# Routing of the last 512 tokens: all four tiles at the end of the retrieval stage instead of two there and two among the steps of the skills stage

### Which function is being tuned?

```python
q = (xn @ w_q.T).reshape(b, t, H, 2, DK)
sim1 = jnp.einsum('bthd,hkd->bthk', q[..., 0, :], keys[:, :, 0, :])
sim2 = jnp.einsum('bthd,hkd->bthk', q[..., 1, :], keys[:, :, 1, :])
s1, i1 = jax.lax.top_k(sim1, K)
s2, i2 = jax.lax.top_k(sim2, K)
all_idx = (i1[..., :, None] * NKEYS + i2[..., None, :]).reshape(b, t, H, K * K)
all_sc = (s1[..., :, None] + s2[..., None, :]).reshape(b, t, H, K * K)
fs, pk = jax.lax.top_k(all_sc, K)
fi = jnp.take_along_axis(all_idx, pk, axis=-1)
wd = expert_down[fi]
wu = expert_up[fi]
hidden = jax.nn.gelu(jnp.einsum('btd,bthkd->bthk', xn, wd), approximate=False)
hidden = hidden * jax.nn.relu(fs)
return jnp.einsum('bthk,bthkd->btd', hidden, wu)
...
# layer 2's skills: two chosen skills and a shared one, each
g = jnp.einsum('bsh,hi->bsi', x, gate_w)
u = jnp.einsum('bsh,hi->bsi', x, up_w)
return jnp.einsum('bsi,ih->bsh', jax.nn.gelu(g, approximate=True) * u, down_w)
```

### What does the change do?

`peer` now forms the scores of all four tiles (the third tile's before the last two of its last 64 products, the fourth's behind them) and routes all four; the last addition of the block's output stays behind the second tile. In `skills` the routing, its buffers, its scores and the waits on them are gone. Tile sizes, fetches, ring and steps stay as they are.

```diff
@@ peer, TensorE
                     if c == 1 and j == 0:
                         late_scores(1)
+                    if c == 1 and j == NJ - 2:
+                        late_scores(2)
                     mm = pe.matmul(ps_o[:, c, :], up[:, j, c * P:(c + 1) * P], hg[1][:, j, :], start=(j == 0), stop=(j == NJ - 1))
             mm.then_inc(o_ready, 1)
+            late_scores(3)
@@ peer, VectorE
             add_out(NPB - 2)
-            for t in range(2):
+            for t in range(3):
                 for _ in pick(NPB, t, late=True):
                     pass
-            add_out(NPB - 1)
+                if t == 1:
+                    add_out(NPB - 1)
+            for _ in pick(NPB, 3, late=True):
+                pass
@@ skills, VectorE
-            def pick(t):
...
-            picks = itertools.chain(pick(2), pick(3))
             dve.wait_ge(block3_step, after["xt_kept"])
             product(0)
...
                     product(i + 1)
-                    next(picks, None)
@@ skills, SyncE
             sp.wait_ge(block3_step, after["xt_kept"])
-            sp.wait_ge(sim_read, 2)
             sp.dma_start(g.x[:, :, at3], a["x"][:, :, at3]).then_inc(early, 16)
@@ skills, GpSimd
                 t, k0 = n // (SLOTS // RROWS), n % (SLOTS // RROWS) * RROWS
-                if t >= 2 and k0 == 0:
-                    pool.wait_ge(vstep, marks["eid", t])
                 pool.wait_ge(vstep, marks["used", n - NRING])
@@ skills, TensorE
-            def scores(t):
...
                     if q == 1:
-                        pe.wait_ge(sim_read, 2)
+                        pe.wait_ge(block3_step, after["xt_kept"])
...
-                if j == 1:
-                    scores(2)
-                if j == 16:
-                    scores(3)
```

More of the change, by code:

```diff
@@ L6 @@
-import itertools
 from contextlib import ExitStack
@@ L1079, in skills @@
         w2 = [ws[:, 4 * i:4 * i + 4, :].rearrange("p f (h d) -> p (f h) d", d=D) for i in range(2)]
[L1081 to L1092, removed]
         dots = sb("dots", [P, 2, RROWS])
@@ L1122, in skills @@
         d_ready, y_done = sem("d_ready"), sem("y_done")
-        sim_ready, sim_read, vstep = sem("sim_ready"), sem("sim_read"), sem("vstep")
+        vstep = sem("vstep")
         mul_done, act_done = sem("mul_done"), sem("act_done")
```

### What did one profiled run look like?

How to read it: one execution, slowest core, us unless ns; L and a number is a source line. 1 busy time by engine, 2 the same in 40 slices (tenths; PEclk the granted TensorE clock), 3 DMA queues, 4 the chain that set the end, 5 groups by cost and what they waited for, 6 DMA issues and landing times. The chain is left out here.

```text
span 1786.1 us, 27146 instructions
## 1 busy us (share of the span) xinstructions
PE 1605.8 (90%) x10778; PEld 952.8 (53%) x10778; DVE 1157.3 (65%) x3304; ACT 436.4 (24%) x671; POOL 474.6 (27%) x361
## 2 busy tenths in 40 slices
PE   7988699999999977988889789966989997988998
PEld 3447578888888854433334334422444583447443
DVE  1549797769687444787866667278623985146776
ACT  2332112021111001333333233110114775132100
POOL 0003215042325040556566653064000000004000
PEclk9999999999999988999999989987999998998999
DMA  9900000000000153655567644101310270000000
GB/s 360 193 6 1 2 1 9 1 9 8 3 8 3 31 181 107 216 154 167 173 226 237 195 141 126 75 0 70 118 59 0 77 240 1 6 1 1 12 12 24
DMA packets 79105, 145.48 MB, mean 81 GB/s; under 512 B 41354, under 2 KB 49666, under 8 KB 76418
## 3 DMA queue, kind: packets, MB, share of 16 engines
q1 hardware_dynamic: 58498, 76.61, 13.1%
q0 software_dynamic: 20480, 67.13, 12.6%
HBM read 137.42 MB, written 10.49 MB: 83 GB/s over the span
## 5 line engine op out<-in xcount | busy, mean ns | idle before, releaser
L514 PE MATMUL peer_ps_h<-all_x,layer_down 128*128 128x256 f32 x768 | 178.3, 385 | 0.7 <-issue 0.7
L650 POOL TENSOR_TENSOR peer_bm<-peer_bm,peer_slots 128x512 f32<-128x512 f32 x36 | 109.0, 3029 | 245.3 <-DVE peer_bm L746 245.3
L1418 PE MATMUL skills_acc<-skills_hid,skills_w 128*128 128x512 f32 x256 | 128.0, 625 | 32.1 <-DVE skills_hid L1151 20.1
L1485 ACT ACTIVATE skills_act_g<-skills_ps_g 128x512 f32<-128x512 f32 x96 | 57.2, 597 | 401.4 <-PE skills_ps_g L1471 290.4
L514 PEld LDWEIGHTS peer_ps_h<-all_x,layer_down 128*128 128x128 f32 x768 | 143.0, 191 | 21.9 <-issue 2.8
L553 PE MATMUL peer_ps_o<-peer_hg,layer_up 128*128 128x256 f32 x640 | 142.3, 380 | 0.5 <-DVE peer_hg L778 0.5
L553 PEld LDWEIGHTS peer_ps_o<-peer_hg,layer_up 128*128 128x128 f32 x640 | 120.5, 190 | 20.6 <-issue 3.3
L595 ACT ACTIVATE peer_hg<-peer_ps_h 128x512 f32<-128x512 f32 x96 | 57.3, 597 | 275.3 <-PE peer_ps_h L514 275.3
L1471 PE MATMUL skills_ps_g<-all_x,skills_w 128*128 128x512 f32 x256 | 121.2, 596 | 0.0
L1471 PE MATMUL skills_ps_u<-all_x,skills_w 128*128 128x512 f32 x256 | 120.3, 592 | 0.0
L1418 PE MATMUL skills_acc<-skills_hid,four_skill 128*128 128x512 f32 x128 | 69.5, 670 | 48.3 <-DVE skills_hid L1151 48.3
(11 more groups left out here) (413 smaller groups left out, 2808.4 us busy)
## 6 DMA issues: line engine op xcount, KB each, us to landing
four_ring<-in_l_w SPq DMA_DIRECT2D x8, 1024.0 KB, 4.9
quant_w<-in_l_w SPq DMA_DIRECT2D x32, 256.0 KB, 4.5
all_early<-in_l_w SPq DMA_DIRECT2D x26, 256.0 KB, 3.8
four_skill<-in_skills SPq DMA_DIRECT2D x2, 3072.0 KB, 9.8
skills_w<-in_skills SPq DMA_DIRECT2D x2, 3072.0 KB
layer_down<-in_down SPq DMA_DIRECT2D x1, 4096.0 KB, 25.7
layer_up<-in_up SPq DMA_DIRECT2D x1, 4096.0 KB, 35.8
expert_rows<-in_up SPq DMA_DIRECT2D x1, 4096.0 KB, 41.4
```

Of the source, the lines that this page charges most:

```text
L514: mm = pe.matmul(ps_h[group % 2][:, r, :], down[:, c, j * P:(j + 1) * P], g.x[:, c, bass.ds(i * PB, PB)], start=(c == 0), stop=(c == C - 1))
L650: pool.tensor_tensor(bm[c % RING][:], bm[c % RING][:], slots[half][:, 2, c * PAIRS:(c + 1) * PAIRS].unsqueeze(2).to_broadcast([P, PAIRS, WJ]),
L1418: mm = pe.matmul(acc[q % 2][c][:], w_down[s][:, m, c * P:(c + 1) * P], hid[j % 4][:], start=(s == 0 and m == 0), stop=(s == 2 and m == M2 ...
L1485: act.activation(act_g[j % 2][:], ps_g[j % 2][:], ACT.Gelu_apprx_tanh).then_inc(gelu_done, 1)
```

### How fast was the old version?

| | |
|---|---|
| time, median of 3 runs | 1787.87 us (1785.62 to 1789.15) |
| profiled execution | 1787.8 us, span 1786.1 us |
| mean granted TensorE clock | 0.95 |
| PE (TensorE matmul) busy | 1605.8 us, 90% |
| PEld (weight load) busy | 952.8 us, 53% |
| DVE (VectorE) busy | 1157.3 us, 65% |
| ACT (ScalarE) busy | 436.4 us, 24% |
| POOL (GpSimd) busy | 474.6 us, 27% |

### What was expected?

The prediction took VectorE alone to set the end of retrieval and the skills steps to wait for gathered rows. It summed 1787.9 + 33 (retrieval) + 1 (clock) - 7 (skills give-back) = 1815 us, range 1802 to 1824.

### Faster or slower?

Slower: a run takes 1.5% more time than it did.

The changed kernel takes 1816.59 us (median of 9 runs, 1810.82 to 1821.82), beside 1788.51 us for the kernel before (10 runs, 1784.78 to 1795.24). The ratio is 1.0154, with a 95% interval of 1.0133 to 1.0175: slower by 1.5%. The profiled execution took 1820.0 us, span 1818.3 us.

What follows compares the result with a forecast made beforehand.

Steps and rivals of the forecast that it cites:

- The term for the end of retrieval: End of the retrieval stage: two added VectorE routings (30.0 us) plus a 2.8 us later addition end it about 33 us later.
- a wait of 2.8 us of the block's last addition for TensorE: End of retrieval: third tile's scores fall into TensorE's last products, so the addition waits until about 643.4 instead of 640.6.
- The term for the clock: End of retrieval: TensorE idles during the added routings, which may cost another 1 us in clock.
- The term for what the steps give back: Skills steps 0 to 28: of 30 us VectorE and 7.2 us TensorE work removed, 7 us is allowed as gain.
- The rival: Skills stage: VectorE's share binds the first 28 steps, all 30 + 7 us return, 1784 us; only faster 0.05, same 0.06 given.
- the routing hid in the time in which the steps wait for the gathered rows: Skills steps: 6.4 us a step with routing, 6.5 us without, so routing hid in waits for rows whose fetches are unchanged.

### Why was the prediction right, and where its reason was not?

The forecast was 1815 us, the sum of 33 us more at the end of the retrieval stage, 1 us for the clock and 7 us given back by the skills stage; 1816.59 us were measured. The large term and its mechanism held. The reason for the small give-back did not, and in the trace the later terms came out otherwise: 29.8 us more at the first step of the skills stage, 6.4 us more again up to step 64, 4.0 us less behind it. That the total hit within 2 us has some luck in it.

**The main cause.** The change moves two routings of 15 us each on VectorE from a place where TensorE had other work to one where it has almost none. At the end of the retrieval stage TensorE's products are done, the next stage starts only when VectorE is through, and so the stage ends later by the two routings: the next stage began at 671.9 us instead of 642.2, and the first step of the skills stage at 739.5 instead of 709.7 us. With the routing added there and also kept among the steps the kernel took 1.0153 times the time before (1.0110 to 1.0195), the same as the whole change (1.0154). The added part alone thus makes a slowdown of this size.

**The term for the end of retrieval**, 33 us, held: two routings in full, and a wait of 2.8 us of the block's last addition for TensorE. A routing was read as 15.0 us from the trace before, and took 671.23 - 656.28 = 15.0 us in the changed kernel too. Both kernels have the second tile's scores as a common point; in the changed one they begin 2.2 us sooner (619.52 against 621.67). Counted from there the next stage begins 671.88 - 619.52 = 52.4 us later after the change and 642.20 - 621.67 = 20.5 us later before it: 31.8 us more. The added wait of the block's addition was (640.47 - 619.52) - (640.58 - 621.67) = 2.0 us.

**The term for the clock**, 1 us, is not to be seen. TensorE idled for most of 30 us and the granted clock fell to 0.50:

```profile
645.00:650.00 5.00, 3.25 (x4) 1.51 (x5) 4.71 (x40) 0.00 (x0) 0.00 (x0) 0.50 0.00 0
...
660.00:665.00 5.00, 0.00 (x0) 0.00 (x0) 4.71 (x40) 0.00 (x0) 0.00 (x0) 0.50 0.01 2
665.00:670.00 5.00, 0.00 (x0) 0.00 (x0) 4.73 (x15) 0.00 (x0) 0.00 (x0) 0.50 0.00 0
```

The fourth tile's scores took 5.75 us in it instead of 3.60, but off the path, since VectorE was still busy with the third tile. The stage behind, from its first instruction to step 0 of the skills stage, took 67.7 us, and 67.5 us in the kernel before. The Trainium skill ("TensorE: Matmul & The Clock Gate", section "What's actually happening") gives half rate, 1.2 GHz, for an idle TensorE and 2.4 GHz for a busy one; the trace agrees, with 0.50 granted here and 1.00 in the steps of the kernels without fetches.

**The term for what the steps give back**, 7 us of 37, was about the right size for a wrong reason. With the routing taken out of the steps and nothing added at the end of retrieval, the kernel took 0.9966 of the time before (0.9946 to 0.9986), 5.9 us less (two of the four tiles used other tiles' lists in it, with as many fetches and steps). The rival, by which all 37 us come back and the changed kernel lands at 1784 us, would have needed 1751 us there. Beside the added part the give-back is smaller still, as far as the noise lets one say: the kernel with the routing in both places is as slow as the changed one.

The step that failed is "the routing hid in the time in which the steps wait for the gathered rows". It rested on 6.4 us a step with routing and 6.5 us without. First, the second figure was counted one step short, for a record that the trace had lost: it is 209.4 / 33 = 6.3 us. Worse, the two stretches are no measure of each other: in the changed kernel, with no routing in either, steps 0 to 28 take 173.6 / 28 = 6.2 us each and steps 28 to 60 take 215.9 / 32 = 6.7 us. Second, when all fetches of rows behind the first three chunks were left out (one profiled execution of each kernel), the routing still cost just as little: steps 0 to 28 took 154.1 us with it and 143.6 us without. In both TensorE had no idle time (154.0 busy of 154.0 us, and 143.0 of 143.0). So there what hides the routing is TensorE's pace. VectorE had 142.1 us of work in those 154.0 us, routing and all; the routing's 27 us (142.1 against 114.8 us) fitted beside TensorE's matmuls. With the fetches in place TensorE's idle time among these steps hardly changed either: 184.0 - 164.0 = 20.0 us with the routing and 174.0 - 155.3 = 18.7 us without.

What the routing did cost is TensorE's own work, its two groups of scores of 3.6 us each. Without fetches, TensorE's second group of matmuls began at these times in steps 0 and 28, first with the routing, then without; the last line of each is VectorE's record of step 28:

```profile
706.10 1.88 PE L1465 MATMUL skills_ps_u<-all_x,four_skill 128*128 128x512 f32 x4
...
855.45 1.88 PE L1465 MATMUL skills_ps_u<-all_x,four_skill 128*128 128x512 f32 x4
862.58 0.74 DVE L1151 SCALAR_TENSOR_TENSOR skills_hid<-skills_ps_u,all_pair_w,skills_act_g 128x512 f32<-128x512 f32 x1
```

```profile
736.61 2.17 PE L1385 MATMUL skills_ps_u<-all_x,four_skill 128*128 128x512 f32 x4
...
879.39 1.88 PE L1385 MATMUL skills_ps_u<-all_x,four_skill 128*128 128x512 f32 x4
882.45 0.74 DVE L1144 SCALAR_TENSOR_TENSOR skills_hid<-skills_ps_u,all_pair_w,skills_act_g 128x512 f32<-128x512 f32 x1
```

That is 149.4 us against 142.8 us, 6.6 us for the routing. VectorE's own records make it 10.5 us, because at step 28 VectorE with the routing runs further behind TensorE (862.58 - 855.45 = 7.1 us) than without it (882.45 - 879.39 = 3.1 us); it catches up later, and over steps 0 to 64 the difference is 7.6 us.

**What the sum left out.** In the trace the steps 28 to 64, with unchanged code, took 234.7 us instead of 218.0, and 231.6 us in the kernel with the removal alone; with the routing in both places they took 217.4 us though the stage started 31.7 us late. The delay therefore is not the cause; the loss goes with the routing's absence from the earlier steps. In these traces, one of each kernel, it shows as longer waits of ScalarE: its waits of over 6 us in these steps add up to 88 and 82 us in the two kernels without routing there, to 56 and 46 us in the two with it, and there is none in the two kernels without fetches, where the steps 28 to 64 differ by only 184.4 - 181.5 = 2.9 us. Why the steps fall into this slower pattern stays open, and so does how much of it is in the timed runs: in the two traces the removal comes out as 16.7 - 10.3 = 6.4 us more over steps 0 to 64 (2.8 us more in the kernel with the removal alone), while the timed runs of the kernel with the removal alone are 5.9 us faster; its profiled execution, at 1785.6 us, was the slowest of its ten. So the give-back is known as small, a few us to either side of none, and not to the us.

### What carries over to other kernels?

Work of an engine that isn't the bottleneck is free only beside work of the one that is: without fetches the two routings cost some 7 us among steps that TensorE fills, and that is TensorE's own scores, while at the end of a stage, behind TensorE's last product, they cost their 30 us in full. Before moving it, look on the timeline at what else runs in the place where it is to go, and price it there at its full length if the answer is nothing. Before giving a wait as the thing that hides it, compare the busy time of the suspected pace setter with the length of the stretch. Count steps on an engine whose records are complete, and don't take one stretch of steps as the measure of another.

### What did the runs show of the hardware?

The fetches of rows slow the steps a good deal: leaving them out shortened steps 0 to 28 by 30 us in both kernels and steps 28 to 64 by 36 and 50 us. A good part of it is idle time of ScalarE for which the trace names no engine ("remote"). In the changed kernel such a gap comes about every six steps, that is every three chunks; here ScalarE's timeline around step 47:

```profile
1027.69 0.60 ACT L1403 ACTIVATE skills_act_g<-skills_ps_g 128x512 f32<-128x512 f32 x1
1044.73 0.60 ACT L1403 ACTIVATE skills_act_g<-skills_ps_g 128x512 f32<-128x512 f32 x1 [16.44 <-remote]
```

Its operand was ready at 1032.0, when TensorE's group for that step ended, and the output buffer was free since 1026.7:

```profile
1030.09 1.88 PE L1389 MATMUL skills_ps_g<-all_x,skills_w 128*128 128x512 f32 x4
```

The activation started 12.7 us later, 2.6 us after GpSimd had issued the last fetch of a chunk:

```profile
1041.15 0.94 POOL L815 DMA_INDIRECT layer_w<-expert_rows,all_route  x1 [0.30 <-issue]
1050.56 0.94 POOL L815 DMA_INDIRECT four_ring<-expert_rows,all_route  x1 [8.47 <-DVE layers_y L1167]
```

VectorE waits for the activation, TensorE for VectorE (6.4 us idle), and GpSimd for the buffer. The waits of ScalarE by what ended them, between 744 and 1145 us:

```profile
ACT skills_act_g L1403 <- remote: 129.6, 12, 16.4
ACT skills_act_g L1403 <- PE skills_ps_g L1389: 67.4, 22, 4.6
```

The same view of the changed kernel without fetches, from 744 to 1062 us, has only this:

```profile
ACT skills_act_g L1399 <- PE skills_ps_g L1385: 192.9, 62, 4.6
```

In seven such gaps (they ended at 844.9 to 1084.8 us) the activation started 1.9 to 3.2 us after the end of a chunk's last issue. That is the pattern of the changed kernel and no rule: in the kernel before, five of ScalarE's seven waits of over 7 us between 744 and 1111 us ended while the issues of a chunk were still running, as here:

```profile
778.53 1.11 POOL L810 DMA_INDIRECT layer_w<-expert_rows,all_route  x1 [0.30 <-issue]
779.16 0.60 ACT L1485 ACTIVATE skills_act_g<-skills_ps_g 128x512 f32<-128x512 f32 x1 [12.30 <-PE skills_ps_g L1471]
779.94 1.08 POOL L810 DMA_INDIRECT layer_w<-expert_rows,all_route  x1 [0.30 <-issue]
```

So the fetches bring about the gaps; what of ScalarE's they hold up wasn't tried. One candidate is its instruction stream: the Trainium skill ("Runtime: NRT & Kernel Launch", section "Instruction fetch mechanics") says that each engine refills its instruction memory through a DMA queue of its own, in blocks, and that this is mostly hidden. The trace of the changed kernel speaks against a late refill: in four of the seven gaps (those that ended at 924.1, 964.5, 1044.7 and 1084.8 us) no packet of an instruction queue was moved. Between 1028 and 1045 us the profile lists a single DMA queue, that of the row fetches (packets, MB, share of 16 engines):

```profile
q0 software_dynamic: 964, 3.14, 66.9%
```

What holds ScalarE up stays open.
